# Graph convolution with residual and layer norm: block sums kept on chip, feature-major, and output batches placed between the last chunks

### What does this kernel compute?

```python
x = _layernorm(x + gnn(x, edge_index, edge_attr, edge_weight))   # 12500 x 128, 212500 edges

def gnn(x, pairlist, f_ij, f_ij_cutoff, ...):
    h = x @ W_in
    Wij = ssp(f_ij[:, 0, :] @ W_f1 + b_f1) @ W_f2 + b_f2          # ssp = softplus - log 2
    x_ij = h[pairlist[1]] * Wij * f_ij_cutoff
    agg = jax.ops.segment_sum(x_ij, pairlist[0], num_segments=n_atoms)
    return ssp(agg @ W_o1 + b_o1) @ W_o2 + b_o2
```

### Which lines change?

The running sums, `keep`, their stores and the table of their rows go. One array `agg_t` (128 features x 12800 nodes, fp32) stays in SBUF, is set to zero in ten pieces at groups 6 to 15, and each chunk's product, now features x nodes (the operands of the matmul swapped), is added to 128 of its columns at an offset that VectorE reads into a register. The pair sums, transposes and copies ahead of the output layers go; the output batches run in the same loop of steps as the chunks, one for every two steps from step 480 on, written out without hardware loops; GpSimd's queue issues the output stores. Other tiles move to make room.

```diff
+OUT_FROM = FIRST + 3 + (CHUNK_FROM[-1] + REGION_GROUPS[-1] + 3) // CHUNKS_PER_GROUP
+LAST_STEP = OUT_FROM + (BATCHES + 6) * STEPS_PER_BATCH
+CLEARS = 10
+        agg_t = sb("agg_t", [P, ROWS], f32)
 # over_edges
+                    if r == 0:
+                        first = 3
...
-                    first, last = -(-(GROUPS + lag + RING) // UNROLL), CHUNK_STEPS // UNROLL
+                    first, last = -(-(GROUPS + lag + RING) // UNROLL), min(OUT_FROM, CHUNK_STEPS - 1) // UNROLL
...
+        def out_batch(i, c, at):
+            steps = c - OUT_FROM - at
+            return steps // STEPS_PER_BATCH if isinstance(i, int) and steps % STEPS_PER_BATCH == 0 else -1
 # TensorE, add_chunk
-                    last = nc.tensor.matmul(ps_c[:, turn(c, r, 2), 0:FEAT], one_hot[:, turn(c, r, ONE_HOTS), t, :],
-                                            chunk[:, turn(c, r, CHUNK_BUFS), t, 0:FEAT],
+                    last = nc.tensor.matmul(ps_c[:, turn(c, r, 2), 0:P], chunk[:, turn(c, r, CHUNK_BUFS), t, 0:FEAT],
+                                            one_hot[:, turn(c, r, ONE_HOTS), t, :],
 # TensorE, at the end of a step
+                    out_first(0, out_batch(i, c, 0))
+                    out_second(0, out_batch(i, c, 3))
 # out_first
+                pe.wait_ge(sum_done, min(CHUNK_FROM[-1] + REGION_GROUPS[-1] + 4 * (b + 1), CHUNKS))
-                nc.tensor.matmul(ps_w[:, slot, :], w_o1_sb[:, :], agg_t[:, slot, :],
+                nc.tensor.matmul(ps_w[:, slot, :], w_o1_sb[:, :], agg_t[:, b * BATCH:(b + 1) * BATCH],
 # ScalarE
-            def store_sum(i, c, r):
-                row = act.value_load(sum_row[0:1, ds(k, 1)], min_val=0, max_val=SUM_ROWS - P)
-                act.wait_ge(sum_done, k + 1)
-                act.nop(nofuse=True)
-                act.dma_start(block_sums[ds(row, P), :], sums[:, slot, :]).then_inc(sum_stored[slot], 16)
...
+                out_ssp(0, out_batch(i, c, 0))
+                rstd_guess(0, out_batch(i, c, 5))
+                normalise(0, out_batch(i, c, 7))
 # VectorE, sum_step
-                k, slot = chunk_of(i, c, r), turn(c, r, SUMS)
+                k = chunk_of(i, c, r)
+                col = dve.value_load(sum_col[0:1, ds(k, 1)], min_val=0, max_val=ROWS - P)
                 dve.wait_ge(chunk_mm, k + 1)
                 if needed(k):
                     dve.wait_ge(sum_done, k)
-                if not isinstance(i, int) or k >= SUMS:
-                    dve.wait_ge(sum_stored[slot], turns(i, c, r, SUMS) * 16)
-                nc.vector.scalar_tensor_tensor(out=sums[:, slot, :], in0=sums[:, turn(c, r - 1, SUMS), :],
-                                               scalar=keep[:, ds(k, 1)], in1=ps_c[:, turn(c, r, 2), 0:FEAT],
-                                               op0=ALU.mult, op1=ALU.add).then_inc(sum_done, 1)
+                else:
+                    dve.wait_ge(agg_clear, CLEARS)
+                nc.vector.tensor_tensor(agg_t[:, ds(col, P)], agg_t[:, ds(col, P)], ps_c[:, turn(c, r, 2), 0:P],
+                                        ALU.add).then_inc(sum_done, 1)
 # VectorE, at the end of a step
+                residual(0, out_batch(i, c, 4))
+                rstd_step(0, out_batch(i, c, 6))
+                out_ssp(0, out_batch(i, c, 1))
```

More of the change, by code:

```diff
@@ L59 @@
 SLOT_FROM = [(sum(REGION_GROUPS[:r]) + r) * GROUP for r in range(REGIONS)]
-SUM_FROM = [(sum(REGION_CHUNKS[:r]) + r * (BLOCKS + 1)) * P for r in range(REGIONS)]
-SUM_ROWS = (CHUNKS + REGIONS * (BLOCKS + 1)) * P
+PAD_FROM = [f + g * GROUP for f, g in zip(SLOT_FROM, REGION_GROUPS)]
 COUNTED = [-(-g * TILES_PER_GROUP // P) for g in REGION_GROUPS]
@@ L64 @@
 SLOT_ROW = 132
-CHUNK_BUFS, ONE_HOTS, SUMS = 6, 4, 6
+CHUNK_BUFS, ONE_HOTS = 6, 4
 GROUPS_OF_EIGHT = P // LOW
+CHUNK_STEPS = FIRST + 1 + -(-CHUNKS // CHUNKS_PER_GROUP)
+STEPS_PER_BATCH = 4 // CHUNKS_PER_GROUP
+OUT_FROM = FIRST + 3 + (CHUNK_FROM[-1] + REGION_GROUPS[-1] + 3) // CHUNKS_PER_GROUP
+LAST_STEP = OUT_FROM + (BATCHES + 6) * STEPS_PER_BATCH
+CLEARS = 10
 assert SPARE >= ATOMS and SECTIONS % 2 == 0
@@ L171, in gnn_program @@
         gath_idx = sb("gath_idx", [P, 2, TILES_PER_GROUP], i32)
[L173 to L176, removed]
+        az, ez, yz, act1 = (arena[:, k * 2 * GROUP:(k + 1) * 2 * GROUP].rearrange("p (s e) -> p s e", s=2)
+                            for k in range(4))
+        h_cut = arena[:, 8 * GROUP:10 * GROUP].rearrange("p (s q f) -> p s q f", s=2, q=TILES_PER_GROUP)
+        tail_of = 10 * GROUP
         gath = arena[:, tail_of:tail_of + 1536].bitcast(bf16).rearrange(
@@ L182, in gnn_program @@
             "p (s t f) -> p s t f", s=ONE_HOTS, t=TILES_PER_GROUP)
-        ring = arena[:, tail_of + 6752:tail_of + 8336].rearrange(
+        ring = arena[:, tail_of + 6784:tail_of + 8368].rearrange(
             "p (s q f) -> p s q f", s=RING, q=TILES_PER_GROUP)
-        acc_in = arena[:, tail_of:tail_of + 6144].rearrange("p (s q e) -> p s q e", s=NODE_SLOTS, q=REGIONS)
         x_in = sb("x_in", [P, NODE_SLOTS, BATCH], f32)
-        h_out = h_arena[:, :].bitcast(bf16).rearrange("p (s k t f) -> p s k t f", s=NODE_SLOTS, k=4, t=PARTS)
-        sums = h_arena[:, 0:SUMS * FEAT].rearrange("p (s f) -> p s f", s=SUMS)
+        h_out = agg_t[:, 6144:9216].bitcast(bf16).rearrange("p (s k t f) -> p s k t f", s=NODE_SLOTS, k=4, t=PARTS)
+        h_rest = agg_t[:, 9216:11264].rearrange("p (s k f) -> p s k f", s=NODE_SLOTS, k=4)
+        past = agg_t[0:BLOCKS, 11264:11264 + CHUNKS]
+        first_f = agg_t[0:1, 11264 + CHUNKS:11264 + 2 * CHUNKS]
         block_low = sb("block_low", [P, CHUNKS], f32)
-        keep = sb("keep", [P, CHUNKS], f32)
-        past = h_arena[0:BLOCKS, 768:768 + CHUNKS]
-        first_f = h_arena[0:1, 768 + CHUNKS:768 + 2 * CHUNKS]
         first_i = sb("first_i", [1, CHUNKS], i32)
[L195 to L201, removed]
+        sum_col = sb("sum_col", [1, CHUNKS], i32)
+        pick = pick_bits[:, :].bitcast(bf16).rearrange("p (s e) -> p s e", s=2)
+        res = arena[:, 8 * GROUP:12 * GROUP].rearrange("p (s k f) -> p s k f", s=NODE_SLOTS, k=4)
+        y_out = rbf_in[:, 0:2, :].rearrange("p s e -> p (s e)").rearrange("p (s k f) -> p s k f", s=NODE_SLOTS, k=4)
         stats = sb("stats", [P, NODE_SLOTS, 4, 6], f32)
@@ L227, in gnn_program @@
         az_done, az2_done = sem("az_done"), sem("az2_done")
-        acc_loaded, res_loaded, out_stored = sems("acc_loaded", NODE_SLOTS), sems("res_loaded", NODE_SLOTS), sems("out_stored", NODE_SLOTS)
-        (pair_sums, agg_done, aggt_mm, aggt_done, z2_done, ez2_done, y2_done, ssp2_done, o_done, res_done,
+        res_loaded, out_stored, agg_clear = sems("res_loaded", NODE_SLOTS), sems("out_stored", NODE_SLOTS), sem("agg_clear")
+        (z2_done, ez2_done, y2_done, ssp2_done, o_done, res_done,
          stat_done, var_done, ln_done, r0_done, newton, shift_done, norm_done) = (
-            sem(n) for n in ("pair_sums", "agg_done", "aggt_mm", "aggt_done", "z2_done", "ez2_done", "y2_done",
+            sem(n) for n in ("z2_done", "ez2_done", "y2_done",
                              "ssp2_done", "o_done", "res_done", "stat_done", "var_done", "ln_done", "r0_done",
@@ L330, in over_edges @@
                 loop_chunks[0] = with_chunks
-            for c in range(done, (CHUNK_STEPS if with_chunks else GROUPS) + lag):
+            for c in range(done, LAST_STEP if with_chunks else GROUPS + lag):
                 step(0, c)
             loop_region[0], loop_chunks[0] = 0, False
+        def out_batch(i, c, at):
+            steps = c - OUT_FROM - at
+            return steps // STEPS_PER_BATCH if isinstance(i, int) and steps % STEPS_PER_BATCH == 0 else -1
         def over_batches(engine, step, lead=0, lag=0):
@@ L410, in load_chunk @@
                     chunk_loaded[slot], 16)
[L412 to L427, removed]
             def res_load(i, c):
@@ L439, in res_load @@
                     res_loaded[c % NODE_SLOTS], 16)
[L441 to L479, removed]
+            def load_all(windows):
+                def step(i, c):
+                    if exists(i, c) and c % 2 == 0:
+                        load_section(i, c, windows)
+                    if isinstance(i, int) and group(i, c) == FIRST:
+                        sp.wait_ge(row_dve, ROW_STEPS)
+                    for r in range(CHUNKS_PER_GROUP):
+                        load_chunk(i, c - 3, r)
+                    res_load(0, out_batch(i, c, 4))
+                over_edges(sp, step, 0, 6, True)
@@ L482, in _ @@
+            sp.wait_ge(padded, 3)
+            wide = sp.value_load(wide_flag[0:1, 0:1], min_val=0, max_val=1)
+            with sp.If(wide < 1):
+                load_all(True)
+            with sp.Else():
+                load_all(False)
         @block.gpsimd
@@ L558, in _, with out_store @@
                 over_edges(pool, general, 2, 0, False)
-            def add_pairs(i, c):
+            def out_store(i, c):
                 if not there(i, c):
                     return
[L563 to L569, removed]
```

(205 more changed lines are left out.)

39 lines of the change are left out of this document (9 added, 30 removed).

### Where does the old version spend its time?

The page is one execution under the profiler, slowest core; times in us unless marked ns, Lnnn a source line. Parts: engine busy times, 40 slices in busy tenths (PEclk is TensorE's granted clock), DMA queues, the critical chain, the costliest instruction groups (busy, mean ns, idle before and its releaser), DMA issues. The chain is left out here.

```text
span 2788.0 us, 80991 instructions
## 1 busy us (share of the span) xinstructions
PE 2080.7 (75%) x15981; PEld 1687.9 (61%) x16168; DVE 2388.8 (86%) x8659; ACT 1456.5 (52%) x3630; POOL 1707.2 (61%) x1720
## 2 busy tenths in 40 slices
PE   4566666667666668888888888888888887777755
PEld 4445545455454456666666667666666676777743
DVE  6677777777777789999999999999999998777867
ACT  1456666666566555555555555555555554000068
POOL 4167777777777767777777777777777776000021
PEclk9888888988888989999999999999999999999998
DMA  4633333333333367777777777777777776899885
GB/s 150 212 88 97 97 98 98 98 98 98 97 95 95 98 186 212 210 212 211 209 211 211 210 212 218 212 212 212 210 212 211 211 212 189 251 256 257 257 279 194
DMA packets 353290, 501.65 MB, mean 180 GB/s; under 512 B 61480, under 2 KB 180720, under 8 KB 353114
## 3 DMA queue, kind: packets, MB, share of 16 engines
q1 hardware_dynamic: 194086, 335.58, 45.0%
q0 software_dynamic: 54288, 114.24, 11.4%
q10 hardware_dynamic: 104845, 51.07, 6.2%
HBM read 323.62 MB, written 177.01 MB: 180 GB/s over the span
## 5 line engine op out<-in xcount | busy, mean ns | idle before, releaser
L526 POOL DMA_INDIRECT slots<-arena,row_idx x1664 | 1646.0, 989 | 656.5 <-issue 510.1
L702 PE MATMUL ps<-arena 128*128 128x128 f32 x5728 | 766.1, 280 | 77.4 <-DVE h_arena L1135 76.7
L702 PEld LDWEIGHTS ps<-arena 128*128 128x128 f32 x5728 | 688.8, 192 | 102.5 <-DVE arena L1119 73.2
L689 PE MATMUL ps<-w_f_sb,arena 128*128 128x128 f32 x3328 | 478.5, 291 | 223.6 <-DVE arena L1075 223.3
L1119 DVE SCALAR_TENSOR_TENSOR arena<-arena,block_low,ramp_sb 128x512 f32<-128x512 f32 x716 | 532.7, 746 | 57.2 <-DMA arena<-slots 50.1
L850 ACT ACTIVATE arena<-ps,cut_sb 128x128 f32<-128x128 f32 x1664 | 474.2, 367 | 203.3 <-PE ps L677 202.9
L1098 DVE SCALAR_TENSOR_TENSOR rank_all<-ramp_sb,hi_f,next_slot 128x104 f32<-128x104 f32 x1664 | 535.0, 322 | 16.9 <-DVE row_idx L1110 13.6
L1101 DVE SCALAR_TENSOR_TENSOR next_slot<-ramp_sb,hi_f,next_slot 128x104 f32<-128x104 f32 x1664 | 536.4, 322 | 0.0
L687 PEld LDWEIGHTS ps<-bias,ones 128*128 128x128 bf16 x416 | 40.3, 97 | 817.3 <-DVE arena L1075 706.1
L689 PEld LDWEIGHTS ps<-w_f_sb,arena 128*128 128x128 f32 x3328 | 477.5, 207 | 17.5 <-issue 5.0
L654 PE MATMUL ps<-rbf_in,w_f_sb 128*128 128x512 f32 x832 | 467.4, 645 | 6.9 <-DMA rbf_in<-rbf_t 6.9
(11 more groups left out here) (120 smaller groups left out, 1138.2 us busy)
## 6 DMA issues: line engine op xcount, KB each, us to landing
arena<-slots SPq DMA_DIRECT2D x716, 264.0 KB
head_arena<-dst SPq DMA_DIRECT2D x208, 256.0 KB
block_sums<-h_arena ACTq DMA_DIRECT2D x716, 64.0 KB
slots<-arena,row_idx POOLq DMA_INDIRECT x1664
h_win<-h_parts SPq DMA_DIRECT2D x208, 96.0 KB, 2.6
arena<-block_sums SPq DMA_DIRECT2D x75, 256.0 KB, 3.8
rbf_in<-rbf_t SPq DMA_DIRECT2D x208, 84.0 KB
h_parts<-h_arena SPq DMA_DIRECT2D x25, 384.0 KB, 3.4
```

Source lines behind the costliest of these rows:

```text
L526: nc.gpsimd.indirect_dma_start(out=slots, out_offset=bass.IndirectOffsetOnAxis(ap=row_idx[:, c % RING, q:q + 1].bitcast(u32), axis=0), in_ ...
L689: last = nc.tensor.matmul(ps_w[:, c % 2, q * FEAT:(q + 1) * FEAT], act1[:, c % 2, q * P:(q + 1) * P], w_f2_sb[:, :], start=False, stop=(q ...
L702: last = nc.tensor.matmul(ps_c[:, turn(c, r, 2), 0:FEAT], one_hot[:, turn(c, r, ONE_HOTS), t, :], chunk[:, turn(c, r, CHUNK_BUFS), t, 0:FEAT],
```

### What were the times without the change?

| what | value |
|---|---|
| time, median of 3 runs | 2791.81 us (2791.07 to 2792.84) |
| profiled execution | 2789.94 us, span 2788.0 us |
| VectorE (DVE) busy | 2388.8 us, 86% |
| TensorE (PE) busy | 2080.7 us, 75% |
| GpSimd (POOL) busy | 1707.2 us, 61% |
| ScalarE (ACT) busy | 1456.5 us, 52% |
| DMA | 501.65 MB, HBM written 177.01 MB |

### What happened to the run time?

Run time went up by 9.3%.

The changed kernel takes 3050.12 us (median of 4 runs, 3046.2 to 3057.14) against 2791.44 us: ratio 1.093, 95% interval 1.0909 to 1.095. It is slower by 259 us. The profiled execution has a span of 3044.3 us.

A forecast was written before the change was run, and what follows sets the result against it. VectorE was taken to set the pace while edge groups and block sums run together. Exposed loads +136 us, lost pointer -30, sums alone -5, end -25 gave +76, trimmed a little: 2855 us, range 2725 to 2975.

The forecast's parts named there:

- the read exposed by 0.55 us per step: Where groups and sums run together: value loads partly hidden behind queued VectorE work, 0.55 us exposed per step, 248 steps, +136 us.
- price of a whole load: One value load, as on ScalarE's queue: 281 ns read, two register operations of about 152 ns, an assertion, some 0.7 us.
- the gap of the first sum: In each step the first sum follows a 0.16 us cast that itself waits, so little queued work hides its load.
- the upper end of the range: Slowest time the prediction allowed for the whole changed kernel: 2975 us.
- 60 ns off each sum for the lost scalar pointer: VectorE's sums lose their scalar pointer, 744 against 682 ns at 128x512: about 60 ns for each of 496, -30 us.
- 30 us off the end: After the groups: sums alone -5 us by lighter DMA traffic, sums and output batches in one stretch 242 against 267, -25 us.
- strongest way to the other side: Loads run wholly behind queued VectorE work, only gains of 30 + 5 + 40 us stay: about 2717 us; faster had 0.25.

### Why the forecast had the direction and not the size

**The main cause.** The change makes VectorE read a column number from SBUF into a register ahead of each of 716 sums. With the sums sent to fixed places, so that no register is read (and the sums are not those asked for), the changed kernel took 2688.74 us instead of 3050.12: the reads cost 361 us, and all the rest of the change gains 103 us on the 2791.44 us of before. The same read added to the kernel before, its value unused, made it 3136.14 us. The cost has two parts. They fall mainly in two hardware loops where edge groups and chunks run together, six steps to a turn and two sums to a step; VectorE, 98% busy there before, sets the pace.

**Idle time behind the read.** The forecast had the read exposed by 0.55 us per step, 136 us in all, because work already queued on VectorE would cover part of it. The mechanism was right; the step that failed is the size of this term, 0.55 us a step where 1.11 us was measured. (Its price of a whole load, some 0.7 us, is also more than its rows add up to, 0.60 us.) The step in the second of these loops is (38.94 - 32.30) / 6 = 1.11 us longer with the reads than without: VectorE stands idle for 0.53 us ahead of each sum, two sums a step, against 0.05 us without reads, which is 0.96 us, and it is busy for 0.14 us more (5.42 against 5.29 us a step). Of the 331.8 us that the reads cost between groups 175 and 415 this part is about 262 us, what is left when the reloading below is taken off at some 70; 496 gaps of 0.53 us would be 263 us. The forecast took the gap of the first sum, behind a 0.16 us cast, for the step's whole cost (0.61 us was measured there); the second sum, behind a 0.35 us operation, has a gap of its own of 0.35 us, and the sum at the head of a turn one of 1.2 us. With the reads of five steps in six issued behind operations of 0.68 and 0.74 us the gaps ahead of their sums vanished, the second loop's turn fell to 33.70 us and the time to 2834.71 us. The read itself lasted as long as before (median 303 against 304 ns); its place had left nothing for the engine to do.

**Code loaded again.** This part was not in the forecast's sum at all. Each read adds instructions: in one turn of a loop with groups and chunks the trace records 265 on VectorE before, 311 after. In the first such loop VectorE then waits for 4.0 to 5.4 us at the end of each of 19 turns, while 84 packets of instructions arrive in 700 us; in the second loop the gap is 1.2 us and none arrive. Forty one-column clears put ahead of both loops gave the second loop the stalls as well, and 3162.19 us; moving the first loop's code on by 173 instructions and the second's by 256 took the stalls from the first, with 2984.96 us. The work in the loops was the same in all three, so the place of the code decides, and the stalls cost the changed kernel about 70 us (67 measured, and the few us that the added instructions cost). Without them the time, 2984.96 us with the added clears in it, is still at the upper end of the range, 2975: the mis-sized gaps alone use the range up. Loops with 265 records a turn (before) and 251 (no reads) did not stall where they stood. The Trainium skill, Runtime: NRT & Kernel Launch, section Instruction fetch mechanics, says that most engines hold two blocks of 256 instructions and that a branch to code outside them has to wait for a fetch. The traces agree in kind: the stall comes at the branch, with instruction packets, and by place. Where the blocks begin they do not show. Counted from the first instruction of the assembled programs, the loops with reads, 311 to 314 instructions long, stalled in five cases, which start 99 to 139 instructions into a block of 256, and not in five others, which start 16 to 83 into one; by that count all ten would fit two blocks. If 103 to 116 further instructions stand ahead of a program when it is loaded, the rule gives all ten cases as they came out, and the four loops without reads on VectorE too. That number is fitted to the stalls; no run shows it.

**What the forecast had right.** It took 60 ns off each sum for the lost scalar pointer, 30 us in all; the sum went from 342 to 274 ns in the kernel without reads, whose groups with chunks took 1286.5 instead of 1321.8 us, 35 us less. (The kind of operation and the place of its result changed with the pointer; they were not tried apart.) It took 30 us off the end for the merged output batches and the lighter DMA traffic; 43 us were measured with the reads and 67 without. Its strongest way to the other side, 2717 us if the reads ran wholly behind queued work, had the right cause; with no reads at all it was 2689 us, and with five sixths of them hidden 2834.71 us, the first loop still stalling.

The terms add up: 262 for idle time and 70 for reloading, less 35 for the sums and 43 for the end, and 3 for the start, are 257 of the 259 us. The 262 is a remainder and so cannot fail this sum; its check is the 263 us from the counted gaps.

### What carries over to other kernels?

On an engine that sets the pace, price a register read by what the engine has queued when the read comes: here 0.53 us of idle time per read behind short operations and nothing behind long ones, so issue it well ahead, behind the longest operation. After a change that lengthens a loop's body, compare the instruction queue's packets inside the loop and the gap at its end with those of before. The array kept on chip gained 103 us only in a kernel without the reads, which leaves the right sums out. The best complete version tried, with early reads, is still 43 us slower than before; its first loop's turn is 3.83 us longer than its second's, and without that, 20 turns of it, it would take some 2758 us, an estimate that no run tested.

### What did the runs show of the hardware?

In these loops TensorE's clock falls after a long stall of VectorE. After TensorE had been idle for 3.95 us, waiting for a sum, in the stall of 4.45 us,

```profile
1831.71 1.01 PE L666 MATMUL ps<-arena 128*128 128x128 f32 x3 [3.95 <-DVE agg_t L1057]
```

its granted clock was 0.50 of full speed, 1.2 of 2.4 GHz; windows of the changed kernel, the clock behind the five engines:

```profile
1822.00:1826.00 4.00, 3.39 (x30) 2.55 (x29) 3.83 (x13) 1.72 (x5) 2.45 (x3) 1.00 0.56 160
1831.70:1835.00 3.30, 3.29 (x21) 3.23 (x22) 2.78 (x10) 0.00 (x0) 0.00 (x0) 0.50 0.00 0
1835.00:1838.00 3.00, 3.00 (x11) 2.17 (x11) 2.40 (x10) 1.14 (x4) 1.73 (x2) 0.53 0.27 64
1840.00:1850.00 10.00, 7.84 (x67) 6.18 (x66) 9.04 (x32) 6.31 (x17) 6.05 (x6) 1.00 0.59 170
```

Over 1100 to 1650 us, inside the first loop, the mean granted clock was 0.93 in the changed kernel and 0.99 with the code moved and the stalls gone:

```profile
1100.00:1650.00 550.00, 396.43 (x2994) 326.78 (x3033) 422.12 (x1555) 246.83 (x621) 312.40 (x312) 0.93 0.52 147
1100.00:1650.00 550.00, 410.14 (x3273) 331.95 (x3315) 460.56 (x1700) 270.13 (x680) 343.92 (x341) 0.99 0.58 160
```

How much of a stalled turn's extra time is the lower clock was not tried apart; it is inside the 70 us. Where the blocks of code begin once a program is loaded, and why the stalls of the 40-instruction kernel are longer (6.1 against 4.5 us in the first loop), stays open.
